# Fixed places for the small jobs around prob times v in an attention loop

## What was changed

Each of the 7 steps of a group now has a fixed number of jobs ahead of prob times v and behind it (`ITEM_PLAN`), the same in every group. The output goes ahead of prob times v in step 2 in every group. Prob times v runs one step behind the scores, and the copy of the sums moves with it from step 1 to step 0. The turn of the second to last group comes in step 4 in place of 5. ScalarE no longer waits for a free `prob` buffer, and units wait for q and k only where a new one is first used.

```diff
-        def group_items(g):
-            steps = [[] for _ in range(STEPS)]
-            more = with_turn(g + 1, units(g + 1, LEAD, UNITS)) if g + 1 < NG else []
-            for i, item in enumerate(more):
-
-                last = g + 2 == NG
-                steps[(STEPS - 2 if item[0] == "turn" else i) if last else i * STEPS // len(more)].append(item)
+        ITEM_PLAN = ((1, 1), (0, 1), (0, 0), (1, 0), (1, 1), (1, 0), (1, 1))
+        def group_items(g):
+            queue = with_turn(g + 1, units(g + 1, LEAD, UNITS)) if g + 1 < NG else []
+            steps = []
+            for first, second in ITEM_PLAN:
+                steps.append((queue[:first], queue[first:first + second]))
+                queue = queue[first + second:]
+            assert not queue
             if g:
-                steps[NORM_AT + (g == NG - 1)].append(("output", g - 1))
+                steps[NORM_AT][0].insert(0, ("output", g - 1))
                 if g % GK == 0:
-                    steps[TURNED_AT].append(("attn", g // GK - 1))
+                    steps[TURNED_AT][1].append(("attn", g // GK - 1))
...
-        LAG_V = 2
+        LAG_V = 1
+        PV_AFTER = [[gs - LAG_V] if gs >= LAG_V else [] for gs in range(NG * STEPS)]
...
-                        if gs >= PR:
-                            eng.wait_ge(S_("pv_step"), gs - PR + 1)
                         eng.wait_ge(S_("scores_made"), gs + 1)
...
-                    wait_q(eng, g // GP)
-                    wait_k(eng, g, c)
+                    if u == 0:
+                        wait_q(eng, g // GP)
+                    if u % (UNITS // 2) == 0:
+                        wait_k(eng, g, c)
                     wait_slot(item)
...
                     scores(gs)
-                    if gs >= LAG_V:
-                        weigh_v(gs - LAG_V)
-                    for item in ITEMS[g][step]:
+                    for item in ITEMS[g][step][0]:
+                        MAKE[item[0]](*item[1:])
+                    for done in PV_AFTER[gs]:
+                        weigh_v(done)
+                    for item in ITEMS[g][step][1]:
                         MAKE[item[0]](*item[1:])
```

More of the change, by code:

```diff
@@ L243, in group_items @@
         def group_items(g):
-            steps = [[] for _ in range(STEPS)]
-            more = with_turn(g + 1, units(g + 1, LEAD, UNITS)) if g + 1 < NG else []
-            for i, item in enumerate(more):
-                last = g + 2 == NG
-                steps[(STEPS - 2 if item[0] == "turn" else i) if last else i * STEPS // len(more)].append(item)
+            queue = with_turn(g + 1, units(g + 1, LEAD, UNITS)) if g + 1 < NG else []
[4 more added lines that the diff above has]
+            assert not queue
             if g:
-                steps[NORM_AT + (g == NG - 1)].append(("output", g - 1))
+                steps[NORM_AT][0].insert(0, ("output", g - 1))
                 if g % GK == 0:
-                    steps[TURNED_AT].append(("attn", g // GK - 1))
+                    steps[TURNED_AT][1].append(("attn", g // GK - 1))
             return steps
         ITEMS = [group_items(g) for g in range(NG)]
-        THROUGH = PRO + [item for steps in ITEMS for items in steps for item in items] \
+        THROUGH = PRO + [item for steps in ITEMS for first, second in steps for item in first + second] \
             + [("output", NG - 1), ("attn", KT - 1)]
@@ L1085, in _ @@
                 eng.wait_ge(S_("wo_split"), 1)
-                for gs in range(NG * STEPS - LAG_V, NG * STEPS):
+                for gs in range(sum(PV_AFTER, [])[-1] + 1, NG * STEPS):
                     weigh_v(gs)
```

## The program it belongs to

```
qh, kh, vh = split_heads(q @ wq + bq), split_heads(k @ wk + bk), split_heads(v @ wv + bv)
scores = einsum('bhsk,bhtk->bhst', qh, kh) / sqrt(16)
attn   = softmax(scores)
wv_    = einsum('bhst,bhtk->bhsk', attn, vh)
x      = x + tanh(g_xattn) * (merge_heads(wv_) @ wo + bo)
```

## Baseline

| what | value |
|---|---|
| time, median of 3 (range) | 230.36 us (229.87 to 230.88) |
| the profiled execution: its own time, its span | 230.7 us, 228.9 us |
| busy TensorE, VectorE, ScalarE, GpSimd | 212.2, 160.9, 152.7, 37.8 us |
| reduces of the units (L678) | 64, 61.2 us, 989 ns each |
| exp (L563) | 112, 57.3 us |
| prob times v (L1054) | 34.6 us busy |
| scores (L1041), units (L981) | 25.0 and 26.8 us busy |

### Its profile

One profiled execution on the slowest core, in us unless ns is written; L12 is line 12 of the kernel. 1 busy time (PEld: TensorE's weight loads), 2 busy tenths in 40 slices (PEclk: granted clock), 3 DMA queues, 4 the chain that ended last, 5 costly groups with the idle time before them and its releaser, 6 DMA issues.

```text
span 228.9 us, 4957 instructions; the slowest of 8 cores (226.4 to 228.9 us)
## 1 busy us (share of the span) xinstructions
PE 212.2 (93%) x1867; PEld 168.2 (73%) x1867; DVE 160.9 (70%) x330; ACT 152.7 (67%) x314; POOL 37.8 (17%) x54
## 2 busy tenths in 40 slices
PE   8869699899999999999889979999989999999994
PEld 8759478454554544545347979999989999999994
DVE  1657497888888787877113478698698888878652
ACT  3375233867889877677882278887686888888540
POOL 9259820000000404040400100600000000000000
PEclk9999799999999999999999999999999999999999
DMA  6962564679800000500060005536634465300001
GB/s 173 215 174 76 226 266 182 251 184 250 276 31 0 3 0 3 183 4 1 3 183 3 0 0 188 177 127 205 229 114 154 156 205 168 129 4 0 0 3 46
DMA packets 16136, 26.27 MB, mean 115 GB/s; under 512 B 1416, under 2 KB 13200, under 8 KB 16112
## 3 DMA queue, kind: packets, MB, share of 16 engines
q1 hardware_dynamic: 16112, 25.96, 35.4%
HBM read 19.98 MB, written 0.26 MB: 88 GB/s over the span
## 4 chain that ended last, share of the span: by engine, by line
PE 72%; ACT 9%; DVE 6%; DMA 5%; issue 4%; SPq 2%; POOLq 2%; ACTq 0%; DVEq 0%
PE psum L1135 18%; PE psum L1117 17%; PE psum L1054 9%; PE psum L981 7%; PE psum L925 6%; PE psum L1041 6%; ACT prob L563 5%; DMA ctx_raw<-in_ctxT 4%; DVE mx L678 3%; PE psum L918 2%; PE psum L1007 2%; POOLq L349 2%; ACT w_hi L539 1%; PE psum L996 1%; ACT o_sb L545 1%
## 5 line engine op out<-in xcount | busy, mean ns | idle before, releaser
L678 DVE TENSOR_REDUCE mx<-psum 128x2 f32<-128x800 f32 (+2 forms) x64 | 61.2, 989 | 15.7 <-PE psum L981 15.2
L563 ACT ACTIVATE prob<-psum 128x512 f32<-128x512 f32 (+1 forms) x112 | 57.3, 564 | 16.9 <-PE psum L1041 16.6
L751 DVE TENSOR_TENSOR w_lo<-w_raw,w_hi 128x512 fp32r<-128x512 f32 x56 | 38.4, 686 | 13.1 <-ACT w_hi L539 13.0
L539 ACT ACTIVATE w_hi<-w_raw 128x512 fp32r<-128x512 f32 x64 | 40.2, 629 | 0.0
L1135 PE MATMUL psum<-w_hi,h_hi 128*128 128x256 f32 x128 | 36.3, 283 | 1.2 <-issue 1.1
L1054 PE MATMUL psum<-prob,v_sb 128*17 128x256 f32 (+1 forms) x416 | 34.6, 385 | 1.8 <-ACT o_sb L545 1.8
L1135 PE MATMUL psum<-w_hi,h_lo 128*128 128x256 f32 x128 | 35.9, 281 | 0.0
L1135 PE MATMUL psum<-w_lo,h_hi 128*128 128x256 f32 x128 | 35.9, 280 | 0.0
L598 ACT ACTIVATE r_sb<-psum,cols_c 128x256 f32<-128x256 f32 x64 | 30.3, 473 | 4.7 <-PE psum L1117 3.5
L1117 PE MATMUL psum<-xT_hi,w_hi 128*128 128x256 f32 x128 | 33.2, 282 | 0.0
L1117 PE MATMUL psum<-xT_hi,w_lo 128*128 128x256 f32 x128 | 32.9, 280 | 0.0
(11 more groups left out here) (143 smaller groups left out, 277.7 us busy)
## 6 DMA issues: line engine op xcount, KB each, us to landing
w_raw<-in_W SPq DMA_DIRECT2D x16, 1024.0 KB, 6.7
k_st<-kp_hi SPq DMA_DIRECT2D x14, 200.2 KB, 2.2
k_st<-kp_lo SPq DMA_DIRECT2D x7, 200.2 KB, 2.3
ctx_raw<-in_ctxT SPq DMA_DIRECT2D x2, 400.0 KB, 9.3
q_st<-qp_hi SPq DMA_DIRECT2D x4, 128.0 KB, 2.1
ctx_raw<-in_ctxT SPq DMA_DIRECT2D x1, 402.0 KB, 3.5
ctx_raw<-in_ctxT SPq DMA_DIRECT2D x1, 399.0 KB, 10.1
wk_raw<-in_wk SPq DMA_DIRECT2D x1, 256.0 KB, 4.4
```

What stands on the lines that cost most here:

```text
L539: eng.activation(dst, raw, ACT.Copy).then_inc(S_("we_hi"), 1)
L563: eng.activation(prob[gs % PR][0:r, 0:len(tiles), h, :], score_bank(gs, h)[0:r, 0:S * len(tiles)] .rearrange("p (n s) -> p n s", s=S), ACT ...
L678: eng.tensor_reduce(mx2[:, g % 2, st, :, c], slot_of(item).rearrange("p (h t) -> p h t", h=HG)[:, :, 0:real_width(c)], AX.X, ALU.max).then ...
L751: eng.tensor_tensor(dst, raw, hi.bitcast(fp32), ALU.subtract).then_inc(S_("we_lo"), 1)
```

## Timing with the edit

Faster: a run takes 1.6% less time than it did.

The changed kernel takes 226.65 us (226.54 to 226.76, 4 runs), beside 230.35 us (229.87 to 230.88) for the kernel before: ratio 0.9837, 95% interval 0.9813 to 0.986. That is 3.7 us less.

The account below looks back on a forecast made before the run. The prediction took TensorE, ScalarE and VectorE as close to balance in attention, with short TensorE waits. From 230.4 us it took 1.8 for six full groups and added 0.6 for the late turn: 229.2 us, range 227.2 to 231.0.

Parts of the forecast that it names:

- About 0.3 us saved in each of six full groups: Attention, full groups: prob times v no longer stands 0.26 us for the copy of the sums; 1.8 us saved in all.
- The waits dropped from the queues were long satisfied; I give them nothing: Engine queues in attention: dropping waits that were long satisfied was given no gain.
- under other work: Attention, a group's first step: one step earlier, the last group's sums copy and last product are done while other work runs.
- units between would hide this wait: Prob times v one step behind: its wait for both exps of the step before is hidden where units stand between.
- Five units within two and a half steps: Steps 6, 0 and 4 get two units each; with two slots TensorE waits there for reduces at 0.93 us each.
- The strongest way to the other side: Unit bursts empty VectorE's slack; groups gain nothing or lose 0.2 us each; with the late turn at 1 us, 232 us.
- The charge of 0.6 us for the turn in the second to last group: Second to last group: turn of the maxima, moved to step 4's head, has only scores to hide its wait; 0.6 us added.

## Looking back

### Why the prediction was wrong

The prediction was 229.2 us (227.2 to 231.0); the kernel took 226.65 us, below the range. The direction was right, and two terms of the sum were too small.

The main cause of the measured 3.7 us is the lag of one step together with the new places of the jobs: with all the dropped waits put back into the changed kernel, attention takes 76.40 us by its steps in place of 78.91 us, 2.5 us less. The dropped waits, all of them satisfied, give another 1.0 us (75.40 us). Neither part of the first does it by itself. Prob times v one step behind the scores, with nothing else changed, gave a ratio of 1.0014. The new places and the dropped waits, with prob times v still two steps behind, gave 0.9935, no better than the dropped waits alone with 0.9907 (228.52 beside 230.52 us), since the 1.4 us that the places gave in groups 0 to 5 were lost but for 0.2 us in the last two groups. All three gave 0.9837. By the sums of the steps the lag costs 0.4 us in the old order and gives 1.7 us in the new one. Of these 2.1 us 1.1 us is step 6 of the groups, the short one of a single tile: in group 3 the lag alone makes it 0.22 us longer, since prob times v then waits for the exps just made, the second unit alone 0.23 us, and both together no more than one of them.

- "About 0.3 us saved in each of six full groups", 1.8 us in all: this is the step that failed most. With the waits put back, lag and places gave 0.54 to 0.73 us in five of these groups (10.38 to 9.83 us in group 3) and 0.08 us in the first, 3.1 us in all. The prediction counted the 0.26 us for which prob times v stood for the copy of the last group's sums, and took the unit moved away from it as a cost elsewhere. But the steps that lost a unit gained more than the steps that got one lost: with the new places alone, on top of the dropped waits, step 2 of group 3 fell by 0.36 us and step 3 by 0.26 us, while step 6 rose by 0.23 us and step 0 by 0.09 us, and step 4, with two units in place of the turn, did not rise.
- "The waits dropped from the queues were long satisfied; I give them nothing": the second step that failed. They were satisfied, but they took 100 instructions (4957 before, 4857 without them). Exp began 0.61 us after the start of its scores with such a wait and 0.55 us without it; with this wait alone gone from the kernel before, the time was 229.31 us beside 230.93 us. All the dropped waits are worth 1.6 us of the steps in the kernel before (2.0 us of its time) and 1.0 us in the changed one. With the measured terms the sum is 230.4 - 3.1 + 0.6 - 1.0 = 226.9 us. With only one of the two put right it would have been 227.9 or 228.2 us, so both errors were needed to miss the range.
- That the copy's wait goes by the lag "under other work" was right in mechanism, but not by itself: with the lag alone step 2 lost the 0.26 us and step 6 got 0.22 us longer, because prob times v then waits for the exps of the step just before.
- That units between would hide this wait was half right. In the changed kernel the weight loads of prob times v stand 4.0 us for exp over attention, with the lag alone 4.4 us, before 0.3 us; it is not hidden. But step 6 takes 1.29 us with two units and 1.31 us with one unit and the lag alone, so the second unit fits into the wait.
- "Five units within two and a half steps" stall TensorE at the slots: right as a danger, and the places just avoid it. Step 0 stays at 1.61 us. With every unit and turn behind prob times v, in the same steps, it takes 2.26 us and the kernel 233.84 us: VectorE, not exp, is then late, by 0.75 us where one group passes into the next. The strongest way to the other side was thus a real one, and it is the side of prob times v on which the jobs stand that decides.
- The charge of 0.6 us for the turn in the second to last group came out for the group (0.59 us with the waits put back, 0.46 us in the changed kernel), partly by luck: step 4 with the turn grew by 1.03 us (1.24 to 2.27 us, of which TensorE stood 0.87 us ahead of the turn) and step 0 by 0.43 us, and step 2, for which the prediction had given this group nothing, fell by 0.79 us.

What stays open: how the 1.0 us of the dropped waits shares out between exp and units in the changed kernel (0.99 us for exp and 0.59 us for the units are from the kernel before), what makes up the rest of the lag's gain, and why it gives 0.35 us in some groups of the new order and 0.15 to 0.18 us in groups 2 and 3, and the new places with the lag at two and the waits kept, which was not run.

### What to carry to other kernels

In a loop where two engines hand work to each other in every step, count the waits on each handover, satisfied ones too, and drop those that the order of another engine already ensures. A shorter lag trades one wait for another: here it was worth nothing alone and 1.7 us where other work already stood in the step that has to wait, so try lag and order together and not one after the other. Read a change of order group by group and not by the total: here, with the lag at two, 1.4 us gained in the first six groups hid behind 1.2 us lost in the last two. Where a slower engine is fed in bursts through two buffers, put the first job of the burst ahead of the long work in the feeding engine's queue; one run, with all jobs moved at once, bears this out (233.84 in place of 226.65 us).

### What the runs showed of the hardware that was not expected

A second wait on exp, for a semaphore that has long had its value, makes the way from scores to exp some 0.06 us longer (0.61 and 0.55 us). It shows as a semaphore instruction more on ScalarE (4957 instructions against 4905, for 52 steps), not as idle time with a name of its own. In one execution TensorE's granted clock was 0.51 (the 1.2 GHz level) from 109.5 to 116.5 us of one core, after 9.4 us in which it had been busy for 7.89 us at 1.00, and it was 1.00 again from 116.6 us on; three steps of the last group took 2.76, 1.71 and 1.67 us in that stretch, and 1.58, 1.26 and 1.26 us on a core of the same execution that kept 1.00.
